# Attention and routing blocks of a transformer layer: the order of the work in a block, the home of small scratch tiles, and loads and norms one block earlier

### What is the reference?

```python
    scores = jnp.einsum('bhqd,bhkd->bhqk', q, k)
    scores = scores * tau[:, :, None, None] + delta[:, None, None, :]
    scores = scores / jnp.sqrt(jnp.asarray(DK, scores.dtype))
    p_attn = jax.nn.softmax(scores, axis=-1)
    x = jnp.einsum('bhqk,bhkd->bhqd', p_attn, v)
    x = x.transpose(0, 2, 1, 3).reshape(query.shape[0], -1, H * DK)
    return x @ Wo.T + bo
...
    gates = jax.nn.softmax(xt @ gate_w, axis=-1)
    top_v, top_i = jax.lax.top_k(gates, K)
    top_v = top_v / jnp.sum(top_v, axis=-1, keepdims=True)
    h = jnp.einsum('nd,edf->enf', xt, fc_w)
    h = jax.nn.gelu(h, approximate=False)
    eo = jnp.einsum('enf,efd->end', h, proj_w)
...
x = x + _L0_xcond_ref(_layernorm(x, axis=-1), ctx_1024, ctx_1024, condB_tau[:, None], fside_BxS2_0, ...)
x = x + _L0_ffn_ref(_layernorm(x, axis=-1), L0_ffn_gate_w, L0_ffn_fc_w, L0_ffn_proj_w)
```

### Which lines change?

One table for each engine now serves all blocks, with other units than before. The maxima (`top`), the scratch of the norms (`ln_ps`) and of the top-2 choice lie in PSUM instead of SBUF. The scaling of normed rows is a `scalar_tensor_tensor` with a broadcast operand instead of a `tensor_scalar`. The norm of the rows of block k+2 is done in block k, where it was that of block k+1; the load of the residual rows of block k is issued in block k, where it was in block k+1. The division by the softmax sums is done in 2 pieces of 256 columns instead of 4 of 128. The first four `maxes` alternate between two pairs of banks. Row numbers are kept in the rows themselves.

```diff
-PE_PLAN = {
-    "first": dict(first_rows=3, values=((7, 7), (9, 9), (15, 15), (1, 1))),
-    "middle": dict(first_rows=3, values=((7, 7), (9, 9), (15, 15), (1, 1)), outputs=(4, 5, 6, 6),
-                   second_rows=10, logits=11, turn=13, ranks=14),
...
+PE_PLAN = dict(first_rows=(5, 2), values=((6, 6), (8, 9), (14, 14), (1, 1)), outputs=(4, 4, 4, 5), second_rows=10, logits=11, turn=12, ranks=14)
+ACT_PLAN = dict(first_rows=(5, 2), second_rows=10, logits=11, both_rows=12, gap=13)
+DVE_PLAN = dict(next=0, ahead=(8, 15, 15), divide=((10, 11), (1, 1)), residual=(3, 5), rstd2=6, scale2=6, choose=12, notes=14, places=14)
+
+CHUNKS = {
+    "first": (1, 0, 1, 1, 0, 1, 1, 1, 1, 2, 2, 0, 2, 0, 2, 1),
+    "middle": (1, 1, 0, 1, 0, 1, 1, 2, 2, 0, 2, 0, 2, 0, 2, 1),
+    "last": (1, 1, 0, 2, 0, 0, 1, 1, 2, 1, 2, 0, 1, 1, 2, 1),
 }
-ACT_PLAN = {
-    "first": dict(first_rows=3),
-    "middle": dict(first_rows=3, second_rows=10, logits=11, both_rows=15, gap=14),
...
-DVE_PLAN = {
-    "first": dict(statistics=1, rstd=1, scale=2, divide=((10, 12, 13, 14), (2, 3, 3, 5))),
-    "middle": dict(statistics=1, rstd=1, scale=2, divide=((10, 12, 13, 14), (2, 3, 3, 5)), residual=(7, 8),
-                   rstd2=8, scale2=9, choose=14, notes=15, places=15),
...
-CHUNKS = {
-    "first": (1, 1, 0, 1, 0, 1, 1, 1, 2, 1, 2, 0, 2, 0, 2, 1),
-    "middle": (1, 1, 0, 1, 0, 1, 1, 1, 2, 1, 2, 0, 2, 0, 2, 1),
-    "last": (1, 1, 0, 1, 0, 1, 1, 1, 2, 1, 2, 0, 2, 0, 2, 1),
-}
-
-POOL_PLAN = dict(residual=2, free_rows=4, second_batch=5)
+
+POOL_PLAN = dict(residual=0, free_rows=4, second_batch=5)
 STORE_AT = 8
+ROWS_AT = 5
+RESIDUAL_AT = 12
...
-AHEAD = 2
+AHEAD = 1
...
-        top = sb("top", [P, T, RT, HR])
...
         ln = sb("ln", [P, 5, T])
+        ln_r = sb("ln_r", [P, T])
+        ln_ps = ps[:, SIDE[1], 512 - 5 * T:512].rearrange("p (i t) -> p i t", i=5)
         top8 = sb("top8", [P, T, 8])
-        top8_at = sb("top8_at", [P, T, 8], U32)
+        top8_at = ps[:, SIDE[0], 256:256 + 8 * T].bitcast(U32).rearrange("p (t e) -> p t e", t=T)
+        which_ps = ps[:, SIDE[0], 320:320 + 2 * T].rearrange("p (s t) -> p s t", s=2)
...
-        row_no = sb("row_no", [P, T])
...
+        top = ps[:, MAXB[0], 512 - T * RT * HR:512].rearrange("p (t r i) -> p t r i", t=T, r=RT)
+        first_top = chosen[:, 0].rearrange("p t (r i) -> p t r i", r=RT)
...
+        row_no = rows[:, :, :, D + 1].bitcast(I32)
...
-                    if pre and not post and c == STAGES - 1:
-                        load_next()
-                    if post and c == 0:
-                        sp.wait_ge(pads_written, 16)
-                        wait(sp, rows_ready, k - 1)
-                        settle(sp, sp_passed)
-                        sp.wait_ge(out_stored, 16 * k)
-                        load_block(x1, k - 1, res_loaded)
+                    if not post and c == STAGES - 1:
+                        load_rows(1)
+                    if k + 2 < NBLK and c == ROWS_AT:
+                        load_rows(k + 2)
                     if post and c == STORE_AT:
                         store_x1(k - 1)
+                    if c == RESIDUAL_AT:
+                        sp.wait_ge(pads_written, 16)
+                        wait(sp, rows_ready, k)
+                        settle(sp, sp_passed)
+                        sp.wait_ge(out_stored, 16 * (k + 1))
+                        load_block(x1, k, res_loaded)
...
-                    if pre and u == plan["first_rows"]:
-
+                    if pre and u == plan["first_rows"][min(k, 1)]:
+
+                        wait(pe, pos_ready, k - 1)
                         first_rows(k + 1, n_first)
...
             for t in range(T):
-                maxes(0, 0, t)
+                maxes(0, 0, t, (MAXB, KEYS)[t % 2])
...
-                    for c in chunks_at(kind(post, pre), u):
-                        if post or c >= AHEAD:
-                            weight_high(k, c)
...
                     if post and u == plan["gap"]:
                         gap_exponential(k - 1)
+                    for c in chunks_at(kind(post, pre), u):
+                        if post or c >= AHEAD:
+                            weight_high(k, c)
...
-                    var, half_bits, r, a, b = (ln[:, i, :] for i in range(5))
+                    var, half_bits, a, b, final = (work[:, i, :] for i in range(5))
...
-                        last = dve.tensor_scalar(dst(t), src[:, t, :], mv[:, t, 0:1], ln[:, 2, t:t + 1], ALU.subtract, ALU.mult)
+                        last = dve.scalar_tensor_tensor(out=dst(t), in0=src[:, t, :], scalar=mv[:, t, 0:1],
+                                                        in1=work[:, 4, t:t + 1].to_broadcast([P, D]), op0=ALU.subtract, op1=ALU.mult)
...
-            statistics1, rstd1, scale1 = rows_norm(x_in, lambda t: x_in[:, t, :])
-            statistics2, rstd2, scale2 = rows_norm(x1, lambda t: rows[:, t, 0, 0:D])
...
+            statistics1, rstd1, scale1 = rows_norm(x_in, lambda t: x_in[:, t, :], ln_ps, ln_r[:])
+            _, first_rstd, first_scale = rows_norm(x_in, lambda t: x_in[:, t, :], ln, ln_r[:])
+            statistics2, rstd2, scale2 = rows_norm(x1, lambda t: rows[:, t, 0, 0:D], ln_ps, ln_r[:])
...
-                n = slice(t * P, (t + 1) * P)
+                n = slice(2 * h * P, 2 * (h + 1) * P)
                 link(dve.reciprocal(attnT[:, m, n], ps[:, SUMB, n]))
-                dve.tensor_tensor(attnT[:, m, n], ps[:, OUTB, n], attnT[:, m, n], ALU.mult).then_inc(attn_ready, 1)
+                dve.tensor_tensor(attnT[:, m, n], ps[:, OUTB, n], attnT[:, m, n], ALU.mult).then_inc(attn_ready, 2)
...
-                    if pre:
-                        if u == plan["statistics"]:
-                            dve.wait_ge(x_loaded, 16 * (k + 2))
+                    if not post and u == plan["next"]:
+                        dve.wait_ge(x_loaded, 16 * 2)
+                        statistics1()
+                        dve.wait_ge(q_ready, KD)
+                        rstd1()
+                        scale1(xn_ready)
+                    if k + 2 < NBLK:
+                        if u == plan["ahead"][0]:
+                            dve.wait_ge(x_loaded, 16 * (k + 3))
                             statistics1()
-                        if u == plan["rstd"]:
+                        if u == plan["ahead"][1]:
+                            dve.wait_ge(xT_copied, KD * (2 * k + 2))
                             rstd1()
-                        if u == plan["scale"]:
+                        if u == plan["ahead"][2]:
                             scale1(xn_ready)
```

More of the change, by code:

```diff
@@ L288, in build @@
         y_added, taken = sem("y_added"), sem("taken")
+        assert max(PE_PLAN["first_rows"]) < 6
         def kind(post, pre):
@@ L373, in body, with load_rows @@
             def body(k, post=True, pre=True):
[L374 to L379, removed]
-                    load_next()
+                def load_rows(j):
+                    sp.wait_ge(xT_made, KD * j)
+                    load_block(x_in, j, x_loaded)
                 for c in range(U):
@@ L400, in _ @@
             body(NBLK - 1, pre=False)
-            sp.wait_ge(rows_ready, NBLK - 1)
-            sp.wait_ge(out_stored, 16 * NBLK)
-            load_block(x1, NBLK - 1, res_loaded)
             def load_tile(t, slot):
@@ L488, in _ @@
                 link(pool.iota(dst[:], pattern=[[base_step, E]], base=0, channel_multiplier=0, allow_small_or_imprecise_dtypes=True))
-            link(pool.iota(row_no[:], pattern=[[P, T]], base=0, channel_multiplier=1, allow_small_or_imprecise_dtypes=True))
+            link(pool.iota(row_no, pattern=[[P, T], [0, 2]], base=0, channel_multiplier=1))
             link(pool.memset(ones_pad[:], 0.0))
@@ L651, in row_tile, with maxes @@
                 return slice(HALF * r, HALF * (r + 1))
-            def maxes(k, m, t):
+            def maxes(k, m, t, banks=MAXB):
                 b = k // HALVES
@@ L660, in maxes @@
                     wait(pe, topT_copied, KD * k + m)
-                wait(pe, maxes_read, PAIRS * k + T * m + t)
+                wait(pe, maxes_read, PAIRS * k + T * m + t - (1 if banks == KEYS or k + m == 0 else 0))
                 for r in range(RT):
-                    pe.matmul(ps[:, MAXB[r], 0:HR * KV], qT[row_tile(r), m, t * P:(t + 1) * P],
+                    pe.matmul(ps[:, banks[r], 0:HR * KV], qT[row_tile(r), m, t * P:(t + 1) * P],
                               kz[row_tile(r), m, b].rearrange("p i k -> p (i k)"), start=True, stop=False)
                 for r in range(RT):
-                    last = pe.matmul(ps[:, MAXB[r], 0:HR * KV], ones_bf[row_tile(r), :],
+                    last = pe.matmul(ps[:, banks[r], 0:HR * KV], ones_bf[row_tile(r), :],
                                      dparts[row_tile(r), b:b + 1, :].to_broadcast([HALF, HR, KV]), start=False, stop=True)
@@ L744, in body @@
             def body(k, post=True, pre=True):
-                plan = PE_PLAN[kind(post, pre)]
```

(64 more changed lines are left out.)

8 lines of the change are left out of this document (removed).

### What does the profiler show before the change?

One profiled execution on the slowest core, in us unless ns is written; L12 is line 12 of the kernel. 1 busy time (PEld: TensorE's weight loads), 2 busy tenths in 40 slices (PEclk: granted clock), 3 DMA queues, 4 the chain that ended last, 5 costly groups with the idle time before them and its releaser, 6 DMA issues.

```text
span 485.6 us, 9531 instructions
## 1 busy us (share of the span) xinstructions
PE 392.2 (81%) x3086; PEld 273.8 (56%) x3087; DVE 293.2 (60%) x774; ACT 190.4 (39%) x316; POOL 188.1 (39%) x186
## 2 busy tenths in 40 slices
PE   1868886948875884872599899999999999999980
PEld 1533223423331422320378688888989898899870
DVE  5244568587867768757647965555455455555540
ACT  1516983647736573662044112222222222222210
POOL 6211873334746158446400742332222222233221
PEclk9969997979989788857679989999999999999996
DMA  6321462245335153432410962333332222233221
GB/s 204 110 65 44 123 224 65 88 129 172 111 86 157 45 180 120 125 109 90 125 31 18 225 131 45 46 51 48 50 46 43 43 44 45 49 54 56 26 22 20
DMA packets 37694, 42.09 MB, mean 87 GB/s; under 512 B 4276, under 2 KB 32540, under 8 KB 37660
## 3 DMA queue, kind: packets, MB, share of 16 engines
q1 hardware_dynamic: 30508, 32.30, 22.5%
q0 software_dynamic: 7152, 9.34, 12.3%
HBM read 27.55 MB, written 14.08 MB: 86 GB/s over the span
## 4 chain that ended last, share of the span: by engine, by line
PE 58%; DVE 21%; ACT 6%; DMA 5%; issue 3%; POOL 3%; SPq 1%; DVEq 0%; POOLq 0%; ACTq 0%
PE ps L843 20%; PE ps L856 15%; PE ps L681 3%; PE ps L869 3%; PE ps L663 3%; DVE top_bf L1139 3%; DVE top L1133 2%; PE ps L647 2%; PE ps L710 2%; PE ps L700 2%; PE ps L618 2%; ACT arena L983 2%; DMA arena<-in_L_xcond_Wo 1%; POOL lists L525 1%; PE ps L820 1%
## 5 line engine op out<-in xcount | busy, mean ns | idle before, releaser
L843 PE MATMUL ps<-arena,fcw 128*128 128x256 f16 (+1 forms) x1104 | 121.3, 261 | 4.2 <-DVE arena L1434 2.5
L1052 ACT ACTIVATE arena<-ps 128x512 f32<-128x512 f32 x78 | 46.6, 598 | 162.2 <-PE ps L843 157.8
L843 PEld LDWEIGHTS ps<-arena,fcw 128*128 x1104 | 97.7, 99 | 18.0 <-issue 6.3
L856 PE MATMUL ps<-prw,arena 128*128 x768 | 95.2, 274 | 2.3 <-DVE arena L1389 2.2
L1387 DVE CAST arena<-arena 128x512 f16<-128x512 f32 x78 | 33.9, 434 | 94.0 <-ACT arena L1052 93.7
L856 PEld LDWEIGHTS ps<-prw,arena 128*128 128x128 f16 x768 | 75.3, 98 | 11.8 <-issue 3.0
L582 POOL DMA_INDIRECT out<-x_in,y_row x20 | 31.7, 1585 | 87.1 <-DVE x_in L1394 77.1
L511 POOL TENSOR_TENSOR fcw<-w_stage,fcw 128x512 f16<-128x512 f32 x32 | 36.8, 1156 | 58.5 <-ACT w_stage L991 58.0
L582 POOL DMA_INDIRECT out<-attnT,y_row x19 | 29.5, 1551 | 73.6 <-DVE attnT L1394 68.1
L1389 DVE TENSOR_TENSOR arena<-arena 128x512 f16<-128x512 f32 x78 | 54.1, 693 | 2.7
L1133 DVE TENSOR_REDUCE top<-ps 128x8 f32<-128x616 f32 x32 | 25.5, 798 | 45.3 <-PE ps L666 45.2
(11 more groups left out here) (185 smaller groups left out, 471.5 us busy)
## 6 DMA issues: line engine op xcount, KB each, us to landing
w_stage<-in_L_ffn_fc_w SPq DMA_DIRECT2D x32, 256.0 KB, 3.1
w_stage<-in_L_ffn_proj_w SPq DMA_DIRECT2D x32, 256.0 KB, 2.8
lists<-x SPq DMA_DIRECT2D x9, 258.0 KB
qT<-lists SPq DMA_DIRECT2D x8, 258.0 KB, 2.8
xnT<-lists SPq DMA_DIRECT2D x8, 258.0 KB, 2.7
x_in<-in_x SPq DMA_DIRECT2D x4, 512.0 KB, 4.3
x<-in_x SPq DMA_DIRECT2D x4, 512.0 KB, 5.2
out<-x SPq DMA_DIRECT2D x4, 512.0 KB, 3.4
```

The source lines that it names most:

```text
L843: last = pe.matmul(o, fcw[:, bass.ds(w + ((2 * k + wp) * F + f * P), P)], xT16[:, s, xp, k * rows:(k + 1) * rows], start=(n == 0), stop=(n ...
L856: last = pe.matmul(ps[:, YB[s], h * D:(h + 1) * D], h16[:, step, hp, f2 * LIST_TILE + h * P:f2 * LIST_TILE + (h + 1) * P], prw[:, bass.ds( ...
L1052: act.activation(h32[:, step % 2, :], ps[:, HID[step % 2], :], ACT.Gelu, scale=1.0 / W_SCALE).then_inc(gelu_ready, 1)
```

### How long did it take before?

| | before |
|---|---|
| time, median of 3 runs (lowest to highest) | 483.09 us (481.77 to 485.74) |
| profiled execution, its own time | 487.31 us |
| its span, first to last instruction | 485.6 us |
| mean granted TensorE clock, share of full | 0.907 |
| TensorE busy | 392.2 us |
| VectorE busy | 293.2 us |
| ScalarE busy | 190.4 us |
| GpSimd busy | 188.1 us |
| chain that ended last, by engine | PE 58%, DVE 21%, ACT 6%, DMA 5% |

### What did the forecast say?

The prediction took the attention stage to be bound by a ping-pong in which TensorE waits for VectorE. Its terms, 12, 4, 4, 3 and 3 us, sum to 26 us, giving 457 us, range 443 to 473 us.

### Did it help?

The kernel now needs 7.4% less time.

The change makes the kernel faster: 449.27 us (445.81 to 450.22, 4 runs) against 484.41 us before (481.77 to 488.07, 4 runs), a ratio of 0.9257 with a 95% interval of 0.9174 to 0.9339. The profiled execution took 448.83 us and its span is 447.1 us. The mean granted TensorE clock rose from 0.907 to 0.937. Busy times fell from 293.2 to 262.3 us on VectorE and from 392.2 to 382.8 us on TensorE; ScalarE (188.5 us) and GpSimd (187.5 us) stayed nearly as they were. The profiled execution of the kernel before, at 487.31 us, was 2.9 us above its median, so the two profiles lie further apart (38.5 us) than the medians (35.1 us).

The account below looks back on a forecast made before the run.

Parts of the forecast that it names:

- The split of the maxima: Attention stage, VectorE: with maxima in PSUM the first half falls from 1.95 to 0.2 us, seven times 1.76, or 12 us.
- The norm chain: Attention stage, VectorE: operations on 128x4 numbers fall from 0.32 to about 0.18 us, some 8 us, half on path: 4 us.
- The earlier residual rows and second norm: Attention stage: second norm in unit 6 instead of 8 and 9 takes some 4 of TensorE's 14.6 us wait.
- The first norm a block ahead, with the divisions: Attention stage: first norm one block ahead and fewer, longer divisions save 3 us.
- The clock: TensorE, waiting less, may hold about 0.9 instead of 0.80 over 41.7 us of matmuls: 3 us.
- The other side: Attention stage: 5 us of new waits in each of four blocks, stretching moved elsewhere, 490 us; slower by over 1%: 0.04.

### Why was the prediction right, with terms that were off?

The prediction was 457 us with a range of 443 to 473 us, and a chance of 0.91 for faster by over 1%. Measured were 449.27 us, a gain of 35.1 us where 26 us were forecast. The place was right: the time went ahead of the experts, which took 242.4 us after and 242.5 us before. The mechanism, TensorE waiting for VectorE's operations that GpSimd's work stretched, was right too; several sizes were not, and one wait that was to shrink nearly stayed.

**The main cause.** In the attention stage small operations of VectorE on SBUF tiles stood until GpSimd's runs of work ended, and TensorE stood behind them. In the kernel before the longest of them, 0.18 us when undisturbed, took 7.32 us: it ended 0.04 us after a scatter issue and five pieces of GpSimd's that ran without a gap, and TensorE idled 6.18 us behind it. With only the scratch tiles moved to PSUM (and the row scaling in its new form) the kernel took 457.2 us against 485.6 us, 28.5 us less; with the tiles left in SBUF and GpSimd's weight split cut to a fraction, which leaves a part of the computation out, it took 449.5 us, some 3 us of it gained in the experts. The new order without the moved tiles took 459.8 us. The two overlap: both shorten TensorE's wait for the normed second rows (14.6 us before, 8.9 us with the tiles alone, none with the order alone), and the new order takes back most of what the tiles gave at the split of the maxima. So the order adds only 7.9 us to what the tiles give.

**The split of the maxima, forecast 12 us: right in the operation, not settled in the time.** With the maxima alone moved to PSUM the first half of the split went from 1.95 to 0.19 us. That gave 11.9 us by the medians and 7.8 us by the ratio, with an interval of some 3 to 13 us. The prediction took the stretch away as if nothing would follow it. For VectorE that was so: with the maxima alone moved its busy time ahead of the experts fell by 12.5 us, and its norms, scaling included, took 37.5 us as against 37.4 us. But TensorE's wait for the normed second rows grew from 14.6 to 19.3 us in that run, and in the whole change TensorE's wait for the split maxima fell by only 1.0 us (below).

**The norm chain, forecast 4 us on the path: undersized.** The operation did fall from 0.32 to 0.17 us as forecast. The step's own sum was low: 12 operations in each of six norms at 0.14 us less are 10 us and not 8, and the trace shows the chain's operations 11.6 us shorter (23.7 to 12.1 us). And the rest of the scratch, beyond the maxima, gave 16.5 us (from 473.7 to 457.2 us); how much of that is the chain and how much the scaling's new form is open. The prediction halved the norm's share as off the path, although TensorE waited 14.6 us in all for the norm's result. It also priced only the 12 small operations and not the scaling, whose longest instance on the rows of the next block was 2.43 us before and 0.48 us after; the new form is slower when undisturbed (476 against 405 ns) and never longer.

**The earlier residual rows and second norm, forecast 4 us: undersized.** Put back alone in the changed kernel they cost 8.3 us, known to some 5 us, and TensorE's wait for the second rows came back with 11.9 us; in the changed kernel it is gone. The step took 4 of the 14.6 us of this wait; with the tiles moved 8.9 us were left of it, and the new order took them all.

**The first norm a block ahead, with the divisions, forecast 3 us: undersized in the new order.** With the norm alone put back into its own block the changed kernel took 11.5 us more. But that isn't its worth in the old order, where TensorE waited only 3.1 us for it. No run had the divisions by themselves; their reciprocals take 2.3 us less of VectorE's time.

**The clock, forecast 3 us: not separated, at most 8.8 us.** The forecast's own numbers, 41.7 us of matmuls at 0.90 instead of 0.80, give 4.6 us. The windows from 22 us to the first expert matmul, before and after:

```profile
22.00:243.10 221.10, 156.56 (x887) 66.98 (x881) 153.92 (x400) 122.57 (x198) 108.13 (x101) 0.84 0.37 116
```

```profile
22.00:204.70 182.70, 145.65 (x876) 59.91 (x875) 122.27 (x360) 119.34 (x195) 107.69 (x101) 0.89 0.45 139
```

Busy time times clock is 156.56 x 0.84 = 131.5 us before and 145.65 x 0.89 = 129.6 us after, so the work is nearly the same and most of the 10.9 us of busy time that went is the higher clock: 131.5 us of work take 156.6 us at 0.84 and 147.8 us at 0.89, an estimate of 8.8 us. TensorE's idle time in the windows fell too, from 64.5 to 37.1 us, and that is the larger part. Busy time isn't all on the path, so 8.8 us is the most that the clock gave.

**The other side, new waits by an order in which engines stand at pieces that aren't ready, 490 us in all:** it didn't come to that, but one such wait did come. In the last block VectorE stands at the residual sum for GpSimd's bias, which is queued behind eight scatters. The timeline after, GpSimd, VectorE and TensorE:

```profile
153.25 0.96 POOL L514 DMA_INDIRECT lists<-rows,pos  x1 [0.30 <-issue]
154.22 1.17 POOL L500 TENSOR_TENSOR fcw<-w_stage,fcw 128x512 f16<-128x512 f32 x1
155.34 2.35 POOL L505 TENSOR_TENSOR x<-x,bo_sb 128x1024 f32<-128x1024 f32 x1
```

```profile
157.72 0.69 DVE L1148 TENSOR_TENSOR x<-ps,x 128x512 f32<-128x512 f32 x1 [6.99 <-POOL x L505]
...
160.07 0.19 DVE L1131 TENSOR_SCALAR top_bf<-ps 128x32 bf16<-128x32 f32 x1
```

```profile
160.55 0.61 PE L662 MATMUL ps<-ident_bf,top_bf 128*128 128x128 bf16 x4 [5.40 <-DVE top_bf L1132]
```

VectorE idles 6.99 us for the bias with the maxima of a later piece behind it, and TensorE idles 5.40 us for them. That is the larger part of TensorE's wait for the split maxima, which fell by only 1 us in total (10.8 to 9.8 us). VectorE's wait for the bias isn't the new order's alone. The kernel before had none, but with only the tiles moved, in the old order, there were two:

```profile
DVE x L1161 <- POOL x L519: 6.1, 2, 4.7
```

There TensorE waited only 1.4 us for the split maxima; it is the new order that puts them behind the residual sum. With the second norm's pieces put back to their old units the longest such wait of TensorE was 1.4 us again, though the wait for the second rows came back and the kernel was slower. So what this wait costs by itself is open.

**The sum.** The 26 us were below the 35.1 us because most terms, the norm chain and the two pieces of the order above all, were too small. That it came as near as this owes something to a second omission: the prediction added its terms as if they were independent, while the moved tiles and the new order, 28.5 and 25.9 us each by itself, share 19 us by the medians and 13 us by the ratios. Two errors in opposite directions brought the sum near, which is in part luck.

### What carries over to other kernels?

When a tiny VectorE operation has a mean many times that of an equal one beside it, look at its start and end against GpSimd's timeline: if both end together they meet. Here moving the small tiles to PSUM took the meetings away, for the scaling together with another form of the operation. Two cures of the same wait don't add, so run each alone before summing them. A piece of an order table taken out singly shows how it fits its neighbours, not what it is worth by itself.

### What did the runs show of the hardware?

- A tensor_scalar of 32 elements a row from SBUF to SBUF took from 0.18 to 7.32 us in the kernel before. The two longest ended 0.04 and 0.05 us after a run of GpSimd's work that had no gap: a scatter issue and five pieces in the longest, so it did not get in between them. The four that began while GpSimd was idle took 0.18 us. With its source in PSUM its seven instances took 190 to 192 ns. The Trainium skill, page "SBUF — State Buffer", section "Who interferes with whom", says that a VectorE tensor_scalar in a 2-port mode and a GpSimd instruction hold a shared pair of ports for a whole instruction, and that the other blocks. The trace agrees in that VectorE waited for GpSimd's instruction; the wait here lasted not one but up to six instructions. The page "VectorE: DVE Perf Modes" of the Trainium skill, section "Mode 2×_2P — use both read ports for one tensor", says that this mode needs SBUF operands because PSUM has only one read port, and the 190 to 192 ns, with no stretched one among them, are in line with it.
- An operation with two SBUF inputs was stretched too, but less: in the run with the maxima alone the norm chain's 4-element operations took 461 and 462 ns in the mean, against 162 ns with GpSimd kept short. Their longest were 1.07 and 1.08 us, about one piece of GpSimd's (1.16 us), and not several as in the tensor_scalar.
- A reciprocal of 128x256 from PSUM took 1,752 ns where one of 128x128 took 948 ns: half as many, 1.85 times as long, save 30.3 - 28.0 = 2.3 us over the stage.
